# Where the last layer's routing work stands inside its attention: indirect transfers one at a time, and routed rows normalised on GpSimd

**Trace summary.** How to read it: one execution, slowest core, us unless ns; L and a number is a source line. 1 busy time by engine, 2 the same in 40 slices (tenths; PEclk the granted TensorE clock), 3 DMA queues, 4 the chain that set the end, 5 groups by cost and what they waited for, 6 DMA issues and landing times. The chain is left out here.

```text
span 1935.0 us, 39051 instructions
## 1 busy us (share of the span) xinstructions
PE 1611.3 (83%) x12652; PEld 1197.3 (62%) x12668; DVE 1264.0 (65%) x3383; ACT 1207.5 (62%) x4191; POOL 788.0 (41%) x763
## 2 busy tenths in 40 slices
PE   4399999499999668999789965999649999949993
PEld 3355555289999546666588855545526666628992
DVE  5599999388888666677567745213336777745554
ACT  2189999189999457788667743433238887813443
POOL 2145555245555531112067867001321445343443
PEclk9799999799999879999989977899669999958996
DMA  3320000110000042433192021100045453342224
GB/s 127 73 108 1 1 1 1 41 38 2 1 2 2 28 112 70 99 84 94 25 311 72 1 88 52 43 0 1 0 107 148 114 160 107 93 158 61 64 60 144
DMA packets 65608, 130.29 MB, mean 67 GB/s; under 512 B 10639, under 2 KB 27074, under 8 KB 63290
## 3 DMA queue, kind: packets, MB, share of 16 engines
q1 hardware_dynamic: 55418, 106.96, 19.2%
q10 hardware_dynamic: 5616, 12.06, 2.0%
q0 software_dynamic: 4384, 8.89, 1.3%
HBM read 92.77 MB, written 52.53 MB: 75 GB/s over the span
## 5 line engine op out<-in xcount | busy, mean ns | idle before, releaser
L1503 ACT ACTIVATE L_E<-L_sc,L_negm 128x128 f32<-128x128 f32 x1024 | 300.4, 405 | 121.3 <-DVE L_negm L1376 120.5
L599 POOL TENSOR_TENSOR B_E<-B_E,B_r 128x512 f32<-128x512 f32 x256 | 268.0, 1047 | 258.9 <-DVE B_r L581 258.9
L593 ACT ACTIVATE B_E<-B_logits,B_m 128x32 f32<-128x32 f32 (+1 forms) x1792 | 364.3, 374 | 9.2 <-DVE B_m L562 8.1
L1376 DVE TENSOR_REDUCE L_negm<-L_sc 128x4 f32<-128x512 f32 x256 | 174.5, 684 | 86.3 <-PE L_sc L1608 77.6
L562 DVE TENSOR_REDUCE B_m<-B_logits 128x16 f32<-128x512 f32 (+1 forms) x256 | 172.6, 674 | 38.0 <-PE B_logits L553 30.7
L1606 PE MATMUL L_sc<-KS,L_QS 128*128 128x512 f32 x256 | 142.0, 555 | 63.7 <-DMA L_QS<-L_qsplit 44.6
L576 DVE TENSOR_REDUCE B_r<-B_E 128x16 f32<-128x512 f32 (+1 forms) x256 | 172.7, 675 | 2.5 <-POOL B_E L599 1.3
L1511 ACT ACTIVATE L_PT<-L_pt 128x512 f32<-128x512 f32 x256 | 167.0, 654 | 0.6 <-PE L_pt L1616 0.6
L1616 PE MATMUL L_pt<-ident,L_E 128*128 128x128 f32 x1024 | 157.0, 276 | 1.6 <-ACT L_PT L1511 1.6
L551 PE MATMUL B_logits<-B_phihi,B_xhi 128*128 128x512 f32 x256 | 153.3, 599 | 5.2 <-DVE B_philo L538 2.5
L1616 PEld LDWEIGHTS L_pt<-ident,L_E 128*128 128x128 f32 x1024 | 123.8, 142 | 23.9 <-ACT L_E L1503 2.0
(11 more groups left out here) (354 smaller groups left out, 3701.7 us busy)
## 6 DMA issues: line engine op xcount, KB each, us to landing
route_rows<-in_F_fill SPq DMA_DIRECT2D x33, 516.0 KB, 20.9
KS<-L_ksplit SPq DMA_DIRECT2D x192, 64.0 KB
L_QS<-L_qsplit SPq DMA_DIRECT2D x42, 256.0 KB
F_xg<-route_rows SPq DMA_DIRECT2D x71, 64.5 KB, 2.0
ew<-in_expert_w SPq DMA_DIRECT2D x1, 4096.0 KB, 15.5
L_cT<-in_ctxT SPq DMA_DIRECT2D x16, 256.0 KB, 5.4
L_ksplit<-L_khi SPq DMA_DIRECT2D x16, 256.0 KB, 2.0
L_ksplit<-L_klo SPq DMA_DIRECT2D x16, 256.0 KB, 2.3
```

What stands on the lines that cost most here:

```text
L593: ins = nc.scalar.activation(e[:, cols], self.bank(k)[:, cols], ACT.Exp, bias=self.m[:, k % 4, g:g + 1])
L599: self.st.nc.gpsimd.tensor_tensor(e, e, self.r[:, k % 2, :].unsqueeze(2) .to_broadcast([128, self.ng, self.size]), ALU.mult).then_inc(self ...
L1376: nc.vector.tensor_reduce(negm[:, k % 4, :], sc[k % 2][:].rearrange("p (h k) -> p h k", h=NHG), AX.X, ALU.max, negate=True).then_inc(s["ma ...
L1503: ins = nc.scalar.activation(e[:, h * 128:(h + 1) * 128], sc[k % 2][:, h * 128:(h + 1) * 128], ACT.Exp, bias=negm[:, k % 4, h:h + 1])
```

**Starting point.**

- time, median of 3 runs: 1945.23 us (1940.44 to 1949.86)
- the profiled execution's own time: 1937.1 us
- its span: 1935.0 us
- PE busy: 1611.3 us (83%)
- DVE (VectorE) busy: 1264.0 us (65%)
- ACT (ScalarE) busy: 1207.5 us (62%)
- POOL (GpSimd) busy: 788.0 us (41%)
- the indirect transfers of the routing (L1037), 64 of them: median 962 ns on POOL, first at 1523.9 us, last at 1740.2 us

**Computes.**

```python
x = x + tanh(g_xattn[3]) * L3_xattn(layernorm(x), ctx, ctx, mask, ...)   # 16 heads of 8
x = x + tanh(g_ffn[3]) * L3_ffn(layernorm(x), gate_w, gate_b, w1, b1, w2, b2)

def L3_ffn(x, gate_w, gate_b, w1, b1, w2, b2):      # E = 8 experts, F = 512
    logits = flat @ gate_w + gate_b
    topv, topi = top_k(logits, 2)
    topw = softmax(topv)
    # every token's row goes through its two experts:
    # gelu(row @ w1[e] + b1[e]) @ w2[e] + b2[e], weighted by topw and summed
```

**Modification.** On GpSimd, the 8 indirect transfers of group n - 2 are no longer issued together around the `rstd` of group n. The first follows the end of that block; the other seven are issued one by one in the next group, each behind a wait for a certain unit's scores (`SEND`). GpSimd, not VectorE, normalises the routed rows of the attention, right after it has computed `rstd`, and completes them there and not one group later. VectorE's normalisation for the next group's queries moves from unit 0 of the group before to unit 6 of the group before that. In the feed-forward stage only the last group is still completed.

```diff
-    def normalise(self, v, m):
+    def normalise(self, eng, ops, m):
...
-            ins = nc.vector.tensor_scalar(self.XR[u][:, j, 0, 1:D], p.X[:, b, 1:D], p.mean[:, b:b + 1], p.rstd[:, b:b + 1],
-                                          ALU.subtract, ALU.mult)
+            ins = ops.tensor_scalar(self.XR[u][:, j, 0, 1:D], p.X[:, b, 1:D], p.mean[:, b:b + 1], p.rstd[:, b:b + 1],
+                                    ALU.subtract, ALU.mult)
...
-    PICK, SLOT, NORMALISE = 2, 10, 15
+    PICK, SLOT, NORMALISE, AHEAD = 2, 10, 15, 6
+    SEND = (0, 1, 3, 6, 7, 9, 11, 12)
...
+            def send(n, i):
+
+                if route and n >= 3:
+                    g.wait_ge(s["sc_ready"], n * UG + SEND[i])
+                    route.scatter(g, n - 3, [i])
+
...
             for n in range(NG):
+                send(n, 1)
                 if n + 1 < NG:
                     split("k", n + 1)
-                if route and n >= 2:
-                    route.complete(g, n - 2)
+                send(n, 2)
                 if route:
                     fold(n)
+                send(n, 3)
                 if n + 1 < NG:
                     split("q", n + 1)
-                if route and n >= 2:
-                    route.scatter(g, n - 2, range(2))
+                for i in range(4, 8):
+                    send(n, i)
                 if n:
                     tail.gpsimd(g, n - 1, (n - 1) % 2)
+                if route and n:
+                    g.wait_ge(tail.rstd_done, n + 2)
+                    if n >= 3:
+                        g.wait_ge(s["aux_full"], turn_of["rows", n - 3] + 1)
+                    route.normalise(g, nc.gpsimd, n - 1)
+                    route.complete(g, n - 1)
                 if route and n >= 2:
-                    route.scatter(g, n - 2, range(2, route.PUTS))
+                    route.scatter(g, n - 2, [0])
+            if route:
+                route.scatter(g, NG - 3, range(1, route.PUTS))
             tail.gpsimd(g, NG - 1, (NG - 1) % 2)
...
             normalise(0)
+            normalise(1)
...
+                    if n + 2 < NG and w == AHEAD:
+                        if n:
+                            v.wait_ge(s["aux_full"], turn_of["x", n] + 1)
+                        normalise(n + 2)
                     if n + 1 < NG:
-                        if w == 0:
-                            normalise(n + 1)
...
-                    if n and route and w == NORMALISE:
-                        v.wait_ge(tail.rstd_done, n + 2)
-                        v.wait_ge(tail.var_ready, n + 1)
-                        if n >= 3:
-                            v.wait_ge(s["aux_full"], turn_of["rows", n - 3] + 1)
-                        route.normalise(v, n - 1)
...
# stage_l3_ffn, gpsimd
-            for m in LAST:
-                route.complete(g, m)
+            route.complete(g, NG - 1)
```

More of the change, by code:

```diff
@@ L1008, in prepare @@
         nc.gpsimd.tensor_tensor(self.rw[:], self.rw[:], self.rw0[:], ALU.subtract).then_inc(self.const_done, 1)
-    def normalise(self, v, m):
-        nc, p, u = self.st.nc, self.p, m % 2
+    def normalise(self, eng, ops, m):
+        p, u = self.p, m % 2
         if m >= 2:
-            v.wait_ge(self.scattered[u], 16 * self.PUTS * (m // 2))
+            eng.wait_ge(self.scattered[u], 16 * self.PUTS * (m // 2))
         if m == 0:
-            v.wait_ge(self.const_done, 7)
+            eng.wait_ge(self.const_done, 7)
         for j in range(GB):
             b = m * GB + j
-            ins = nc.vector.tensor_scalar(self.XR[u][:, j, 0, 1:D], p.X[:, b, 1:D], p.mean[:, b:b + 1], p.rstd[:, b:b + 1],
-                                          ALU.subtract, ALU.mult)
+            ins = ops.tensor_scalar(self.XR[u][:, j, 0, 1:D], p.X[:, b, 1:D], p.mean[:, b:b + 1], p.rstd[:, b:b + 1],
+                                    ALU.subtract, ALU.mult)
         ins.then_inc(self.xr_ready, 1)
@@ L2515, in _ @@
             steps = Steps(v, s["v_step"])
-            route.normalise(v, NG - 1)
+            route.normalise(v, nc.vector, NG - 1)
             banks = {m: (yb[m % 2], tb[m % 2]) for m in LAST}
```

**Estimate beforehand.** TensorE was taken as nearly full, 30.67 of a group's 33.26 us; 4 to 5 us won at the groups' edges and a break-even end sum to about 4 us less: 1941 us, 1932 to 1949 in 8 of 10 cases.

**After the run.** The edit hardly moved the run time (+0.45%).

The changed kernel takes 1954.94 us (median of 26 runs, 1942.71 to 1972.65); the kernel before takes 1945.41 us in as many runs (1932.63 to 1955.46). The ratio is 1.0045, with a 95% interval of 1.0025 to 1.0065: 8.7 us slower, between 5 and 13. The ratios and intervals here are formed from the individual runs in the fast state (one slow run, 1972.65 us, is left out) and are not the quotients of the medians.

A forecast was written before the change was run, and what follows sets the result against it.

The forecast's parts named there:

- The transfers are off the path, and spreading them buys little: Last attention: GpSimd, busy 15.94 of a group's 33.26 us, alone spends time on indirect transfers; spreading them buys little by itself.
- The routed rows leave VectorE for good and are worth about 0.7 us per group: Groups' edge: 1.10 us leave VectorE; about 0.7 us won in each of six or seven groups, 4 to 5 us.
- The normalisation comes back at unit 6, and that move is worth nothing: VectorE's 1.13 us normalisation leaves the groups' edge and returns before unit 6's maximum, where VectorE is packed too; worth nothing.
- The end of the attention is break-even, at most 1 us lost: Before the last rstd: GpSimd's added work, 4.3 us, against its 4.08 us wait; break-even, at most 1 us lost.
- The way to a slower end that was named: GpSimd's later split of Q delays ScalarE's store, rows stretch VectorE: 1.5 us per group, about 1955 us (over 0.5% slower: 0.09).

**Why the prediction was wrong.**

Forecast were 1941 us, a range of 1932 to 1949, and a gain of about 4 us. Measured were 1954.94 us against 1945.41, ratio 1.0045 (1.0025 to 1.0065).

**The main cause.** VectorE's four normalisations for coming queries were moved from the edge of two groups to unit 6 of a group's 16, where GpSimd folds a bias into expert weights (a block of four instructions, 3.8 us). VectorE waits there for GpSimd's instructions to end: the four take 2.62 us, where they took 1.13 us at the groups' edge, and the maximum, the exponential and TensorE's scores wait behind them. A steady group of the last attention takes 34.9 us and not 33.25: over five groups that is 5.9 of the 8.7 us lost; another 1.9 us are lost at the end of the attention, to GpSimd's slower normalisation of the routed rows. With nothing but GpSimd's fold issued earlier, and VectorE's program as changed, the four take 1.10 us and a group 32.6 us; with the move alone in the kernel before, the four take 2.62 us, a group 34.4 us, and the kernel is slower by a ratio of 1.0052 (1.0024 to 1.0079). In that kernel the last such group, which has no normalisation at unit 6, takes 32.9 us. With the normalisations put back to the edge and GpSimd's part of the change kept, a group takes 33.6 us. So the transfers and GpSimd's rows are no rival for the groups beyond 0.3 us, and unit 6 has room for 1.1 us of VectorE's work when the fold is away.

The Trainium skill, "SBUF — State Buffer", section "Who interferes with whom", says that a VectorE instruction in a 2-port mode contends with GpSimd, and that whoever issues first has the shared pair of ports for the whole instruction while the other blocks fully. The same section of the Trainium skill counts tensor_scalar among the operations that can enter such a mode, under conditions on their operands. The same section of the Trainium skill says that a VectorE instruction with two SBUF inputs contends with a GpSimd instruction that reads SBUF. By the ends of the instructions the trace agrees: a normalisation of about 0.3 us ended with GpSimd's cast after 0.75 us and the next with GpSimd's subtraction after 1.44 us, the SCALAR_TENSOR_TENSOR of two SBUF inputs took 1.08 us beside the fold and 0.19 us away from it, and the maximum, a reduction out of PSUM, kept its 0.68 us. Who issued first the recorded starts do not tell (1597.05 us for the first normalisation, 1597.11 us for the cast).

**"The transfers are off the path, and spreading them buys little":** right. GpSimd was busy for 16 of 33 us in a group, and with the normalisation back at the edge the spread transfers and GpSimd's routed rows together left a group at 33.6 us, against 33.25. By the trace those 0.3 us are the fold's too: it came later by a transfer and stretched another operation of VectorE, from 0.67 to 1.09 us.

**"The routed rows leave VectorE for good and are worth about 0.7 us per group":** not borne out. Of TensorE's 2.6 idle us in a group only 0.31 us lay at each of two places at the groups' edge, 0.6 us in all. With the rows on GpSimd and the normalisation left at the edge, a group is only 0.1 us shorter when the hole that the fold made is set aside; moving the normalisation away from the edge, rows left on VectorE, is worth 0.37 us. With the fold issued earlier a group of the changed kernel takes 32.6 us, 0.6 less than before, near the forecast by luck: by TensorE's holes most of it is the 0.44 us around unit 6, where the fold had stretched an operation already in the kernel before. The kernel before with the fold issued earlier, which would part the two, was not run.

**"The normalisation comes back at unit 6, and that move is worth nothing":** this is the step that failed. The prediction counted 1.13 us on one side and 1.13 us on the other; the move alone saves 0.37 us a group at the edge and costs 1.48 us at unit 6. It even quoted a small operation of unit 6 that took 0.83 us beside GpSimd's work, and called unit 6 packed, but did not ask what the normalisation itself would become there. An instruction's duration from a quiet place was used for a place where its neighbours were already stretched (0.61, 0.67 and 0.83 us for operations that take 0.18 or 0.19 us with the fold away). Groups 2 to 6 came out 5.9 to 6.7 us longer, not 3 to 4 us shorter.

**"The end of the attention is break-even, at most 1 us lost":** mis-sized. GpSimd's wait of 4.08 us before the last rstd was to pay for its new work there. GpSimd's four normalisations of routed rows were put at 1.5 to 2 us; they take 3.25 us, 0.81 us each, where VectorE took 0.34. The rstd of group 6, which was to start 1.3 us earlier, starts 0.9 us earlier, counted from the turn of the routed rows. From the last such turn to the last rstd every kernel with GpSimd's new part takes 42.5 to 42.6 us, every kernel without it 40.6 us: 1.9 us lost. The prediction names no row for its 1.5 to 2 us; GpSimd's copy of as many elements, 0.61 us, would have been no guide. The Trainium skill, "GPSIMD Engine Reference", section "4.1 Engine selection", calls GpSimd's elementwise operations of one input roughly line-rate, and those of two inputs about 2 times slower than VectorE's. For this one-input operation, with a mean and an rstd per partition, the measurement differs and decides: 0.81 us against 0.34 us on VectorE.

**The way to a slower end that was named**, a late split of Q and VectorE stretched by GpSimd's rows, had the right time, 1955 us, by luck: its parts were others. GpSimd idled 1.66 us before the split of Q until ScalarE had done its part (1.73 us before the change), so the split was not late by itself. The stretching came from the fold; while GpSimd worked on the routed rows, VectorE's maxima took 0.69 us and its reciprocal 0.96 us, as elsewhere.

**The sum:** 5.9 us (groups 2 to 6, second profiles) and 1.9 us (the end) make 7.8 us; 8.7 us were measured, with 5 to 13 us in the interval. Not settled is the head of the attention, from the first scores to the turn of the routed rows in group 1, where ScalarE's store of Q starts 1 us later: 60.2 us in one profile of the kernel before and 65.8 us in another, 66.2 and 66.0 us in two of the changed one, so that a difference of 1 or 2 us there could not be read from one profile each. The whole kernel's times are also too wide to rank the partial kernels: with the normalisation back at unit 0 the ratio was 1.0033 (1.0005 to 1.006), with the fold earlier 1.0021 (0.9991 to 1.005), with the move alone 1.0052, more than the 4.1 us by which its groups are longer. Their order rests on the groups' lengths in the traces.

**What to carry to other kernels.**

When work is moved to another place in an engine's program, its duration does not move with it: look at what the neighbouring engine does at the new place, and whether small operations there are already longer than elsewhere (0.83 us for one that takes 0.18 us was the sign here). Elementwise work of VectorE from SBUF to SBUF and blocks of elementwise work of GpSimd are best kept apart in time; issuing GpSimd's block earlier, an edit of two lines, was worth 2.3 us a group, more than the 0.7 us that the change had set out to win. Before pricing work that is to leave a place, look how long the critical engine idles there: here 0.31 us twice. Where a kernel's time scatters by 20 us, read a steady stretch that repeats within 0.1 us.

**What the runs showed of the hardware.**

- A GpSimd copy on one single partition (1x512, 0.60 us) is part of the same block as the wide ones, and costs GpSimd as much as a copy of 128x508 (0.61 us).
- An indirect transfer being issued held VectorE's normalisation up by 0.1 us at most. With the fold out of the way, the four took 1.10 us while a transfer overlapped them by 0.1 to 0.2 us, the same as without one. In the kernel before, three groups in each of two profiles have a whole transfer (0.96 us) inside the four: the last of them took 0.45 to 0.47 us and not 0.34, and ended 0.02 us behind the transfer. GpSimd spent its usual 0.96 us on it.
- GpSimd's normalisation with two values per partition takes 0.81 us for 128x127, more than its copy of four times as many elements (0.61 us for 128x508); VectorE takes 0.34 us for it.
